# Selective scan: spreading a chunk's preparation over the two chunks ahead of it

## What was changed

The preparation of chunk n+1 stood between steps 6 and 18 of chunk n, with `du` at 31. Now it is in two parts. The early part of chunk n+2 is done in chunk n: `x0` at 22, `x1` at 25 (`bst` at 26), `d0` at 28, `d1` at 30. The late part of chunk n+1 is done in chunk n: `d2` at 1, `d3` at 3, `ct` at 7, `sp` at 12, `e0` at 13, `du` at 28. `yd0` and `yd1` move from 16j+11 and 16j+13 to 16j+8 and 16j+10. With this each of the 15 steps with something extra on PE has one: 1, 3, 4, 5, 7, 8, 10, 20, 21, 22, 24, 25, 26, 28, 30. The units that DVE multiplies whole are 10 and 11 instead of 15 and 16, and the odd ones that it leaves to ACT are 3, 27, 31 instead of 5, 9, 13 (the number per chunk stays 16 halves). u has three buffers instead of two, B 12 instead of 14, loaded 8 pairs ahead instead of 9. Before the first step, the early part of chunk 1 is now prepared as well, ahead of the first loads of B.

```diff
...
 CHUNKS = [(b, kk, c, n == 0) for b in range(B) for kk in range(4)
           for n, c in enumerate(range(NCH) if kk < 2 else range(NCH - 1, -1, -1))]
 NU = 32 * len(CHUNKS)
-AHEAD = 9
+AHEAD = 8
 def on_vector(it, g):
     m = it % 32
-    return m in (15, 16) or g == 1 and m % 2 == 1 and m not in (5, 9, 13)
+    return m in (10, 11) or g == 1 and m % 2 == 1 and m not in (3, 27, 31)
 def scan_order():
-    prep = {6: "x0", 7: "x1", 9: "ct", 11: "d0", 12: "d1", 13: "d2", 14: "d3", 17: "sp"}
+    early = {22: "x0", 25: "x1", 28: "d0", 30: "d1"}
+    late = {1: "d2", 3: "d3", 7: "ct", 12: "sp"}
+    turn = {20: "t0", 21: "t1"}
     NC = len(CHUNKS)
-    turn = {20: "t0", 21: "t1"}
-    order = [("fetch", 0)]
-    for k in prep.values():
-        order += [(k, 0), (k + "_", 0)]
-        if k == "x1":
-            order.append(("bst", 0))
-    order += [("e0", 0), ("du", 0)]
+    order = []
+    for n in range(2):
+        order.append(("fetch", n))
+        for k in list(early.values()) + (["d2", "d3", "ct", "sp"] if n == 0 else []):
+            order += [(k, n), (k + "_", n)]
+            if k == "x1":
+                order.append(("bst", n))
+        if n == 0:
+            order += [("e0", 0), ("du", 0)]
     order += [("bb", P) for P in range(AHEAD)]
     for s in range(NU + 24):
         n, m = divmod(s, 32)
...
             order.append(("ye", j))
         if s < NU and s % 2 == 0:
             if m == 0:
-                if n + 1 < NC:
-                    order.append(("fetch", n + 1))
+                if n + 2 < NC:
+                    order.append(("fetch", n + 2))
             if s // 2 + AHEAD < NU // 2:
                 order.append(("bb", s // 2 + AHEAD))
             order.append(("dbu", s // 2))
...
             order.append(("ex0", s))
         if 0 <= s - 2 < NU:
             order.append(("fwd", s - 2))
-        if s < NU and n + 1 < NC and m in prep:
-            order.append((prep[m], n + 1))
+        if s < NU and n + 2 < NC and m in early:
+            order.append((early[m], n + 2))
+        if s < NU and n + 1 < NC and m in late:
+            order.append((late[m], n + 1))
         for at, kind in turn.items():
             j, r = divmod(s - at, 16)
             if r == 0 and 0 <= j < 2 * NC:
...
             order.append(("evv", s - 2))
         if 0 <= s - 3 < NU:
             order.append(("back", s - 3))
-        for at, kind in ((11, "yd0"), (13, "yd1")):
+        for at, kind in ((8, "yd0"), (10, "yd1")):
             j, r = divmod(s - at, 16)
             if r == 0 and 0 <= j < 2 * NC:
                 order.append((kind, j))
-        if s < NU and n + 1 < NC and m == 18:
+        if s < NU and n + 1 < NC and m == 13:
             order.append(("e0", n + 1))
         for at, kind in ((17, "yl"), (20, "t0_"), (21, "t1_"), (23, "yst")):
             j, r = divmod(s - at, 16)
             if r == 0 and 0 <= j < 2 * NC:
                 order.append((kind, j))
+        if s < NU and n + 2 < NC:
+            if m in early:
+                order.append((early[m] + "_", n + 2))
+            if m == 26:
+                order.append(("bst", n + 2))
         if s < NU and n + 1 < NC:
-            if m in prep:
-                order.append((prep[m] + "_", n + 1))
-            if m == 8:
-                order.append(("bst", n + 1))
-            if m == 31:
+            if m in late:
+                order.append((late[m] + "_", n + 1))
+            if m == 28:
                 order.append(("du", n + 1))
     return order
...
-    NBB = 14
+    NBB = 12
...
-        ur, de, du = ph.bufs(2, "u", 2, TL), ph.bufs(2, "de", 2, TL), ph.bufs(2, "du", 2, TL)
+        ur, de, du = ph.bufs(3, "u", 2, TL), ph.bufs(2, "de", 2, TL), ph.bufs(2, "du", 2, TL)
...
-        par_ld, u_ld, y_ld, y_st = ph.sems(2), ph.sems(2), ph.sems(2), ph.sems(2)
+        par_ld, u_ld, y_ld, y_st = ph.sems(2), ph.sems(3), ph.sems(2), ph.sems(2)
...
-                        if x >= 2:
-                            sp.wait_ge(du_done, x - 1)
-                            sp.wait_ge(bk_mm, 32 * (x - 1) - 4)
+                        if x >= 3:
+                            sp.wait_ge(du_done, x - 2)
+                            sp.wait_ge(bk_mm, 32 * (x - 2) - 7)
...
-                            e.dma_start(ur[x % 2][:, h, :],
-                                        U[kk % 2, b, h, :, c * TL:(c + 1) * TL]).then_inc(u_ld[x % 2], 16)
+                            e.dma_start(ur[x % 3][:, h, :],
+                                        U[kk % 2, b, h, :, c * TL:(c + 1) * TL]).then_inc(u_ld[x % 3], 16)
...
-                        pe.wait_ge(u_ld[x % 2], 32 * (x // 2 + 1))
+                        pe.wait_ge(u_ld[x % 3], 32 * (x // 3 + 1))
...
-                                                 ur[x % 2][:, h, q * SL:(q + 1) * SL], start=(h == 0), stop=(h == 1))
+                                                 ur[x % 3][:, h, q * SL:(q + 1) * SL], start=(h == 0), stop=(h == 1))
...
-                                         ur[x // 2 % 2][:, h, s0 * SL:(s0 + 1) * SL], start=False, stop=False)
+                                         ur[x // 2 % 3][:, h, s0 * SL:(s0 + 1) * SL], start=False, stop=False)
...
-                        pl.wait_ge(u_ld[x % 2], 32 * (x // 2 + 1))
+                        pl.wait_ge(u_ld[x % 3], 32 * (x // 3 + 1))
...
-                        nc.gpsimd.tensor_tensor(du[x % 2], de[x % 2], ur[x % 2], ALU.mult).then_inc(du_done, 1)
+                        nc.gpsimd.tensor_tensor(du[x % 2], de[x % 2], ur[x % 3], ALU.mult).then_inc(du_done, 1)
...
```

## The computation

```python
delta = softplus(dts + delta_bias)          # dts: x_proj, then dt_proj, of u
dA = exp(dt[..., None] * A4)                # per position, channel, state
h  = dA * h + (dt * ut)[..., None] * bt     # the recurrence along the positions
y  = einsum('bkdn,bkn->bkd', h, ct)         # sum over the 16 states
out = y + u * D
```

## Where the time went without the edit

| | |
|---|---|
| time, median of 3 runs | 19735.61 us |
| the profiled execution: its time, its span | 19773.69 us, 19771.9 us |
| scan phase, first to last scan instruction | 7192.2 to 18870.3 us |
| TensorE (PE) busy, share of the span | 15701.9 us, 79% |
| VectorE (DVE) | 16201.1 us, 82% |
| ScalarE (ACT) | 14469.7 us, 73% |
| GpSimd (POOL) | 12303.3 us, 62% |
| mean granted TensorE clock | 0.901 of full |
| HBM read, written | 1522.41 MB, 276.82 MB |

### Profiler output for the unedited kernel

The page is one execution under the profiler, slowest core; times in us unless marked ns, Lnnn a source line. Parts: engine busy times, 40 slices in busy tenths (PEclk is TensorE's granted clock), DMA queues, the critical chain, the costliest instruction groups (busy, mean ns, idle before and its releaser), DMA issues. The chain is left out here.

```text
span 19771.9 us, 306417 instructions
## 1 busy us (share of the span) xinstructions
PE 15701.9 (79%) x109886; PEld 11325.2 (57%) x109886; DVE 16201.1 (82%) x20931; ACT 14469.7 (73%) x28204; POOL 12303.3 (62%) x8425
## 2 busy tenths in 40 slices
PE   8999999892222678888888888888888888888865
PEld 5666667550000246666666666666666666666632
DVE  6777773557777889999999999999999999999943
ACT  5666663332222469999999999999999999999943
POOL 1111110004444149999998888899999998888843
PEclk9999997885555889999999999999999999999966
DMA  1000000111111233333333333333333333333333
GB/s 56 16 13 14 14 14 31 58 36 42 34 37 35 106 143 113 124 113 121 115 124 127 124 130 125 127 126 113 124 113 119 115 126 129 124 128 127 129 106 107
DMA packets 829783, 1819.10 MB, mean 92 GB/s; under 512 B 205968, under 2 KB 436848, under 8 KB 822512
## 3 DMA queue, kind: packets, MB, share of 16 engines
q1 hardware_dynamic: 828272, 1799.49, 26.9%
HBM read 1522.41 MB, written 276.82 MB: 91 GB/s over the span
## 5 line engine op out<-in xcount | busy, mean ns | idle before, releaser
L1696 DVE TENSOR_TENSOR_SCAN sc_h<-ps,sc_dBu 128x512 f32<-128x512 f32 x8192 | 9448.8, 1203 | 492.0 <-ACT ps L1563 434.0
L1667 POOL TENSOR_TENSOR sc_dBu<-sc_du,sc_Bb 128x2048 f32<-128x2048 f32 x2048 | 9313.7, 4548 | 1.4
L1530 PE MATMUL ps<-base,sc_h 128*128 128x128 f32 x32768 | 4665.7, 283 | 1397.7 <-DVE sc_h L1696 1019.6
L1563 ACT ACTIVATE ps<-sc_de,sc_A 128x512 f32<-128x512 f32 x8192 | 5608.2, 716 | 110.7 <-DVE sc_h L1696 90.1
L1628 ACT ACTIVATE sc_hs<-ps,sc_CT 128x256 f32<-128x256 f32 x12288 | 4945.7, 486 | 562.0 <-PE ps L1530 489.4
L1530 PEld LDWEIGHTS ps<-base,sc_h 128*128 128x128 f32 x32768 | 3671.9, 143 | 2448.1 <-DVE sc_h L1696 2025.4
L1542 PE MATMUL ps<-base,sc_hs 128*128 128x128 f32 x32768 | 4416.3, 279 | 268.5 <-ACT sc_Yd L1635 268.4
L1542 PEld LDWEIGHTS ps<-base,sc_hs 128*128 128x128 f32 x32768 | 3766.4, 144 | 899.8 <-issue 595.4
L449 DVE CUSTOM_DVE_ANT_0 l_T<-ps,l_rel 128x512 f32<-128x512 f32 x2048 | 1328.9, 686 | 840.7 <-PE ps L357 840.6
L302 POOL TENSOR_SCALAR l_nm<-l_mx 128x1 f32<-128x1 f32 x1024 | 270.7, 279 | 2531.7 <-DVE l_mx L449 2531.7
L416 ACT ACTIVATE l_P<-l_T,l_nm 128x1024 f32<-128x1024 f32 x1024 | 1176.9, 1149 | 319.5 <-POOL l_nm L302 319.5
(11 more groups left out here) (236 smaller groups left out, 18538.5 us busy)
## 6 DMA issues: line engine op xcount, KB each, us to landing
sc_Bb<-BD SPq DMA_DIRECT2D x2048, 512.0 KB, 6.6
sc_u<-U SPq DMA_DIRECT2D x256, 512.0 KB, 4.5
Y<-sc_Yt SPq DMA_DIRECT2D x256, 512.0 KB, 3.3
U<-cv_u SPq DMA_DIRECT2D x32, 2048.0 KB, 12.7
sc_Yt<-Y SPq DMA_DIRECT2D x128, 512.0 KB, 7.8
gt_y<-Y SPq DMA_DIRECT2D x128, 512.0 KB, 5.2
l_raw<-in_x SPq DMA_DIRECT2D x72, 288.0 KB, 4.3
st_x<-in_x SPq DMA_DIRECT2D x8, 2048.0 KB, 15.6
```

Of the source, the lines that this page charges most:

```text
L1530: t = nc.tensor.transpose(hT[g][:, j, h * 128:(h + 1) * 128], h_[:, h, k * 128:(k + 1) * 128], d["ident"])
L1563: nc.scalar.activation(dA[q % 3], de[n % 2][:, h, s0 * SL:(s0 + 1) * SL], ACT.Exp, scale=par[pno(n) % 2][3][:, h, m:m + 1]).then_inc(ex_do ...
L1667: nc.gpsimd.tensor_tensor(dBu[x % 3], du[n % 2][:, :, s0 * SL:(s0 + 1) * SL].unsqueeze(1).broadcast_to([128, 2, 2, SL]), Bb[x % NBB].unsqu ...
L1696: nc.vector.tensor_tensor_scan(hr[P % 3][:, x % 2, h, ::step], dA[(2 * x + h) % 3][:, ::step], dBu[P % 3][:, x % 2, h, ::step], 0.0, ALU.m ...
```

## On the chip

The kernel now needs 1.7% less time.

The changed kernel takes 19419.75 us (median of 4 runs, 19379.45 to 19426.96) against 19753.35 us of the kernel before on the same chip: ratio **0.9827**, 95% interval 0.9808 to 0.9847, so 1.7% faster. The forecast was 394 us less and the medians differ by 334 us. The forecast time was 19342 us; the median lies 78 us above it, inside the range of 19110 to 19600. Of these 78 us, 18 are the median of the kernel before, which was 19735.61 us in the three runs of the forecast and is 19753.35 in these four. The two profiled executions, 19773.69 and 19421.49 us, differ by 352 us; their scan phases, 11678.1 and 11323.5 us, by 355.

A forecast was written before the change was run, and what follows sets the result against it. No single engine was taken as the bound; time is lost where engines wait for each other. Gains of 3.0 us per forward and 3.3 per backward chunk, 64 each, make 403 us, less 9: -394, 19342 us; range 19110 to 19600.

The forecast's parts named there:

- Length of a chunk: Scan chunks: 87.5 us forward and 88.9 backward, against 90.5 and 92.2 before; 403 us gained in all.
- the sum: All waits left per chunk added up: 4.1 us forward instead of 7.1, 3.1 backward instead of 6.4.
- TensorE's first two places: Steps 7 to 9 and 11 to 14: of 5.0 us of waits 0.7 stays, after x1; d0 to d3 cost nothing.
- ACT at the chunk's edge: Steps 27 to 6: new waits of 0.9 us at units 29 and 30, and forward only 1.0 at unit 6.
- Softplus at 12: After softplus: two DVE waits, 0.5 to 0.6 us and another 0.6, together 1.2 us, against 2.1 at the old place.
- The half clock: PE around softplus: 0.3 us per chunk kept for time at half clock.
- the rival's loss: Steps 13 to 19: TensorE stays at half clock, 205 us slower at 5 units per chunk, 19941 us; chance 5%.
- POOL and SP: POOL's 3.83 us wait for e0 goes, gaining nothing; du at 28 and fewer B buffers cost nothing.
- The start: Once, before the first chunk: first B loads come later, first dBu at about 7197 against 7187.71, +9 us.
- The rival with chunks of 85.5 and 87.0 us: Whole scan: the waits go almost wholly, 644 us gained, 19092 us; chance 15%.

The follow-up runs named there:

- one of the experiments: Changed kernel with units 7, 17 and 31 instead of 3, 27 and 31 left whole to ACT: ratio 0.9781 against the kernel before.
- the last kernel: Changed kernel with yd at 11 and 13, x1 at 24, e0 at 16, four idle transposes at 6, units 9, 17, 31 left to ACT: 19138.19 us, ratio 0.9689.

## Looking back

### Why the prediction was right, point by point

- *Length of a chunk.* Forward 4.6 us are lost over the 83.4 of VectorE's work, against 4.1 in the sum; backward 89.0 - 85.8 = 3.2 against 3.1. Of the 403 us that chunks were to give they gave 365, 32 of the missing ones forward. The profiled executions moved by 352 us and the medians by 334, which is most of the rest of the 60 us between forecast and result.
- *TensorE's first two places.* `d0` to `d3` cost nothing, as said. `x1` was given 0.7 us and left a wait of 0.80 forward and 0.57 backward. `x1` at 24 removed it, which is the mechanism of the sum: the unit after an odd step has four products on ACT.
- *ACT at the chunk's edge.* 1.9 us forward, measured 0.75 + 0.42 + 0.34 and 0.08 of lost overlap each, 1.75; the one at unit 6 is forward only, and leaving other units to ACT removed all three. Right in place and size. Wrong in one reason: the sum has ACT "still late from `x1`" at units 29 and 30, but with `x1` at 24 and no wait behind it these two waits stay (0.37 and 0.34 us). They come of ACT's share there.
- *Softplus at 12.* 1.2 us, measured 0.61 + 0.62 and twice 0.08, 1.4: right for the new place. **What failed is the other side of that term**: the analysis booked 2.1 us as the price of the old place, 0.9 more than the new one. Put back there, with the preparation spread, it costs 0.8 us more forward, which fits, and 0.3 less backward, which does not. A wait at one place holds lateness from before it, so the parts of the old loss can't be priced one by one. The forecast did not hang on it: it took the whole loss before, 7.1 and 6.4 us by difference, less the waits that would be left, and those were priced one by one in the new order.
- *The half clock.* 0.3 us per chunk was kept for it; the inner chunks with a stretch after softplus last 0.0 (forward) and 0.1 us (backward) longer than those with none. The falls became rarer, without going. A gap of 1.31 us was followed by the half clock in one of the experiments and one of 0.96 us in the last, and the longest gap ahead of any in these timelines is the 2.11 us of before. Of the Trainium skill's two sections (TensorE: Matmul & The Clock Gate) the one on frequent short idle times, "A second HAM failure mode: psum-queue depth-cycling", agrees with that. It did not become the rival's loss: the falls are fewer than before, not more.
- *POOL and SP.* `du` at 28 or 31: no difference. VectorE waits for `dBu` at no place inside the loop, and POOL no longer for `e0`.
- *The start.* +9 us; the first `dBu` comes 4.8 us later in the span and 7.7 later from the first projection on.
- *Small items.* About 0.5 us of a forward chunk are lost in pieces under 0.2 us, near units 0, 5 and 22, which the sum had at nothing. With `x1`'s and softplus's 0.2 each, less the clock's 0.3, they are the forward miss.
- *A slip.* The rival with chunks of 85.5 and 87.0 us puts the first 0.3 us above its bound; over POOL's 84.3 it is 1.2. Nothing else rests on it.

### What to carry to other kernels

When four engines in order are each over 85% busy, follow the one that stops least and price each stop by who was late and since when; an engine regains only its own slack per step (here 0.45 us per pair for ACT), so work should be placed by that; that two pieces share a step is only a part of it. What a long block costs depends on what stands before it as much as on its place: moving softplus was worth 0.8 us of a forward chunk and nothing of a backward one. Moving one piece by one step, from odd to even, was worth 57 us here, 0.3%. And where a median can move by 40 us with phases that no edit touches, compare the phase that was edited.

### What the runs showed that I had not expected

- What a half-clock stretch of 3.4 us costs depends on its place and on the kernel: 0 to 0.1 us after softplus in the changed kernel, 0.4 to 0.5 us there in the forward chunks that leave 7, 17, 31 to ACT, 1.0 to 1.3 us at unit 6 backward in those, 2.3 us at unit 0 in the last one. Four transposes that nobody reads removed it at unit 6, and moving `e0` from 13 to 16 removed it after softplus.
- ACT's instructions look longer where it runs long stretches with no stop: the mean exponential of chunk 22 went from 719 to 810 ns, the mean product from 489 to 591 ns, in the lines of the changed kernel:

```profile
L1572 ACT ACTIVATE ps<-sc_de,sc_A 128x512 f32<-128x512 f32 x64 | 47.9, 810 | 1.4 <-DVE sc_h L1705 1.4
L1637 ACT ACTIVATE sc_hs<-ps,sc_CT 128x256 f32<-128x256 f32 x98 | 42.5, 591 | 0.6 <-PE ps L1539 0.5
```

The reason is not shown; the last kernel, in which ACT waits less still, has 762 and 532 ns. From start to start nothing changed. In its timeline four products still take 1.42 us, as in the earlier trace rows:

```profile
9201.80 1.56 ACT L1637 ACTIVATE sc_hs<-ps,sc_CT 128x256 f32<-128x256 f32 x4
9203.22 1.33 ACT L1572 ACTIVATE ps<-sc_de,sc_A 128x512 f32<-128x512 f32 x2
```

So a pitch, not a duration, has to be multiplied by a count, and ACT's busy share after the change says less than it seems.
